# Reciprocal and sigmoid by exp and log on ScalarE, six instead of eight pairs of experts weighed there, loads over two queues, a new order

## The chip, the cores and the metric

The kernel runs on one Trainium2 chip, the same program on its 8 cores, each with one of the 8 sequences of the batch (1024 tokens of 128 channels, float32). The cores exchange nothing. The time is the device time of the slowest core in microseconds.

A core has five engines that work side by side and are ordered by semaphores alone: TensorE (PE) multiplies matrices into PSUM, VectorE (DVE) and ScalarE (ACT) read PSUM and SBUF, GpSimd (POOL) reads SBUF, and SyncE (SP) issues transfers. Each serves its own instructions strictly in the order in which they were written.

## The reference

For every token x: a mixture of experts (half of it added to x), an attention-like recurrence over the time, and the same mixture again.

```python
x = x + 0.5 * ffn(layernorm(x))
x = x + attn(layernorm(x))
x = x + 0.5 * ffn(layernorm(x))

# ffn, 8 experts, the best 2 weigh:
scores = xf @ gate_w + gate_b                 # comb: the two best scores, else 0
h  = maximum(einsum('nd,edh->neh', xf, w1) + b1, 0)
eo = einsum('neh,ehd->ned', h, w2) + b2
out = einsum('ne,ned->nd', comb, eo)

# attn, x_sh is x shifted by one token:
key, value = (x * tm + x_sh * (1 - tm) for tm in (tmk, tmv))
receptance = sigmoid(x * tmr + x_sh * (1 - tmr))
k, v, r = key @ Wk.T, value @ Wv.T, receptance @ Wr.T
q  = maximum(u + k_t, w)                      # scan over t
e1 = exp(-w - q);  e2 = exp(u + k_t - q)
a = e1 * a + e2 * v_t;  b = e1 * b + e2;  wkv_t = a / b
return (wkv * r) @ Wo.T + bo
```

## The kernel before

**Units and pairs.** A core's 1024 tokens are four units of 256 (two tiles of 128). The eight experts are four pairs. A step of the mixtures is numbered j = 0 to 31: mixture f (0 or 1), unit u, pair p, with j = 16 f + 4 u + p. For each j, `up` multiplies the turned, normalized tokens by the pair's w1 (three products each, as the high and low parts of both are used), `relu` takes the bank to SBUF on ScalarE with the bias b1, and `down` multiplies by w2 into one of two output banks O. Then the outputs are weighed with `comb` and added. For most pairs VectorE does that: `sum` (`weigh_and_sum`, L680 to L705) is four instructions of 128 columns that read the bank, multiply by the expert's weight and add to the running sum, one after another for each tile. For the pairs in `SCALED` (L32) ScalarE does the weighing: `wa` (L486 to L498) is four scaled copies from the bank to SBUF, then GpSimd adds the two halves (`fold`, L428) and adds the result to x (`join`, L434), on which the first sum of the unit starts (`xb`, L670). SCALED lists pairs for each mixture and unit: 5, 8, 9, 12, 13 in mixture 0 and 16, 20, 24 in mixture 1.

**The recurrence.** For a unit, `diff` and the three `mix` steps form key, value and receptance inputs; `kv` multiplies by Wk and Wv; `dec` (L545) makes e1 and e2 in four activations (two Relu, two Exp); `scanB` and `ev`, `scanA` run the two scans on VectorE; `rcp0` and `rcp1` (L746) invert b in two halves with VectorE's reciprocal; `wkv` or `wkvP` multiplies a by that, on VectorE for unit 0 and on GpSimd for the others. The sigmoid is written as (1 + tanh(x/2)) / 2: one Tanh on ScalarE (`tanh`, L541), half of Wr as the weights (`wrh`, L753), and the row sum of the halved Wr (`rsum` on TensorE, `rsumC` on VectorE), which `wkvr` (L761) adds on the way from PSUM. Then `o` multiplies by Wo and `x2` adds it.

**Normalization.** `stat` and `mom` give mean and variance on VectorE, `rstd` is a power of -0.5 on GpSimd (L404 to L415), and `norm` is done on VectorE or, for the eight listed in `NORM_ON_ACT`, on ScalarE.

**Order.** One list, `ORDER` (L36 to L61), holds all steps of all engines. Each engine walks through it (`walk`, L356) and writes its own steps in that order, each with waits on semaphores for its inputs and for the bank that it fills. So the list sets each engine's queue, and a step that waits holds up everything behind it on its engine.

**Loads.** SyncE issues x of unit 0, w1 in three parts (pairs 0, 1 and 2 with 3), w2 whole, x of units 2 and 3 and the attention's weights (L368 to L376). ScalarE's queue issues `pack` (the vectors, the gate's weights and the biases), x of unit 1 and b2 (L475 to L480), behind a wait for the first GpSimd memsets. ScalarE's first activation is an Exp on a dummy column (L476).

Of the kernel before, what the change touches and what calls it, by code (L numbers as in the profile page):

```python
# [27 lines left out]
BUSY = {"ident": 5, "x": 0, "stats": 1, "moments": 2, "rstd": 1, "turn": 1}  # L28
# [42 lines left out]
def macaron_kernel(nc, x, packed, w1, w2, b2, att_w, out):  # L71
# [13 lines left out]
    def scaled(j):  # L85

        f, u, p = split(j)
        return p in SCALED[f][u]

    def summed(f, u):  # L90

        return [j for j in range((f * UNITS + u) * PAIRS, (f * UNITS + u + 1) * PAIRS) if not scaled(j)]
# [13 lines left out]
    def halves_inverted(u):  # L106
        return max(nth_of(("rcp0", "rcp1"), f"rcp{k}", u) for k in range(TILES))

# [4 lines left out]
        "AT": {"rsum": "rsumC", "kv": "ev", "r": "wkvr"},  # L113
# [10 lines left out]
    with ExitStack() as ctx:  # L124
# [26 lines left out]
        minus_half = sb("minus_half", [P, TILES])  # L151
        table_in = sb("table_in", [P, 1])
# [35 lines left out]
        r_half_w = sb("r_half_w", [P, P])  # L188
        r_ones = sb("r_ones", [P, 1])
        r_half_sum = sb("r_half_sum", [P, 1])  # L190
# [5 lines left out]
        B_ = sb("B_", [P, T])  # L196
        rcp = sb("rcp", [P, T])
# [12 lines left out]
        w2_in = sem("w2_in")  # L210
# [4 lines left out]
        zeroed = sem("zeroed")  # L215
        ident_made = sem("ident_made")
# [16 lines left out]
        rstd_made = {k: sem(f"rstd_made_{k}") for k in LN}  # L233
        neg_made = {k: sem(f"neg_made_{k}") for k in LN}
# [45 lines left out]
        b_made = sem("b_made")  # L280
        rcp_made = sem("rcp_made")
# [36 lines left out]
        def sums(j):  # L318

            f = split(j)[0]  # L320
            mine = [i for s, i in order if s == "sum" and split(i)[0] == f]
            return PAIR * TILES * mine.index(j)

        def o_emptied(j):
            if scaled(j):
                return scaled_made, nth("wa", j)
            return sum_step[split(j)[0]], sums(j) + PAIR * TILES

        def ffn_made(f, u):
# [18 lines left out]

        def normed(k, u):
            return (normed_act[k] if (k, u) in NORM_ON_ACT else normed_dve[k]), norm_count(k, u)  # L350
# [10 lines left out]
        def load(queue, u):  # L361
            queue.dma_start(X0[:, here(u)], x_t[:, here(u)]).then_inc(x_in[u], 16)
# [3 lines left out]
        @block.sync  # L366
        def _(sp):
            load(sp, 0)  # L368
            for lo, hi in ((0, 1), (1, 2), (2, 4)):
                part = slice(lo * PAIR, hi * PAIR)  # L370
                started = sp.dma_start(w1_f[:, part], w1[:, part])
                started.then_inc(w1_in[lo], 16)
            sp.dma_start(w2_f[:], w2).then_inc(w2_in, 16)
            load(sp, 2)
            load(sp, 3)
            sp.dma_start(att_T[:], att_w).then_inc(att_in, 16)  # L376

            def store(u):
                made, steps = ffn_made(1, u)
                for c, t in enumerate(tiles(u)):  # L380
                    sp.wait_ge(made, steps - PAIR * (TILES - 1 - c))
                    sp.dma_start(out_t[:, t], OUT[:, t]).then_inc(out_done, 16)

            walk({"store": store})
            sp.wait_ge(out_done, 16 * TILES * UNITS)

        @block.gpsimd
        def _(pool):
            nc.gpsimd.memset(table_in[:], 0.0)
            nc.gpsimd.memset(minus_half[:], -0.5)  # L390
            nc.gpsimd.memset(r_ones[:], 1.0).then_inc(r_ones_set, 1)
# [12 lines left out]
            def rsqrt(k):  # L404
                def step(u):
                    n = nth(f"rstd{k}", u)
# [4 lines left out]
                    if (k, u) in NORM_ON_ACT:  # L411
                        mine = [n for s, n in order if s == f"rstd{k}" and (k, n) in NORM_ON_ACT]
                        pool.wait_ge(neg_made[k], nth(f"neg{k}", u))
                        pool.wait_ge(rstd_made[k], n)
                        nc.gpsimd.tensor_tensor(shift[k][:, here(u)], neg_mean[k][:, here(u)], rstd[k][:, here(u)], ALU.mult).then_inc(shift_made[k], 1)  # L415
                return step
# [17 lines left out]
            def join_pair(j):  # L434
                f, u, p = split(j)
                n = joined(f, u).index(j)
                pool.wait_ge(fold_made, nth("fold", j))
# [7 lines left out]
                nc.gpsimd.tensor_tensor(flat(XA[f][:, here(u)]), flat(onto[:, here(u)]), fold[:, s_slot(j)], ALU.add).then_inc(join_made, 1)  # L445
# [14 lines left out]
            def divide(u):  # L460
                pool.wait_ge(rcp_made, halves_inverted(u))
# [3 lines left out]
            def quotient(u):  # L465
                pool.wait_ge(b_made, nth("scanB", u))
                pool.wait_ge(a_made, nth("scanA", u))
                nc.gpsimd.tensor_tensor(wkv[:, toks(u)], A_[:, toks(u)], B_[:, toks(u)], ALU.divide).then_inc(wkv_made, 1)

            walk({"rstd0": rsqrt("0"), "rstdL": rsqrt("L"), "rstd1": rsqrt("1"), "x1b": add_bo, "zero": zero_split,  # L470
                  "cs0": split_weights(0), "cs1": split_weights(1), "fold": fold_pair, "join": join_pair, "diffP": difference, "wkvP": divide, "quot": quotient})

        @block.scalar
        def _(act):
            act.wait_ge(zeroed, 1)  # L475
            nc.scalar.activation(table_out[:], table_in[:], ACT.Exp)  # L476
            act.dma_start(pack[:], packed).then_inc(pack_in, 16)
            load(act, 1)
            act.wait_ge(b2_zeroed, 1)
# [471 lines left out]
```

## Time and profile before

| | us |
|---|---|
| median of 3 runs | 93.75 (92.93 to 96.1) |
| the profiled execution | 93.16 |
| its span on the slowest core, 5 | 91.3 |
| spans of the eight cores | 88.6 to 91.3 |
| TensorE busy (matmuls) | 79.6, 87% |
| VectorE busy | 74.6, 82% |
| ScalarE busy | 56.5, 62% |
| GpSimd busy | 38.4, 42% |

The span runs from the first to the last instruction of the profiled core; the time around it is 1.86 us. Busy shares are averages over the whole span: the first 5 us are loads, the last 20 us have other limits than the middle. Matmuls are pipelined, so a busy TensorE is not one at its peak. Idle time of an engine has a releaser, the instruction that ended it. [...]

### The profile page before, as it was taken

What the parts mean: (1) busy time and instruction counts of PE and PEld (TensorE: products, weight loads), DVE (VectorE), ACT (ScalarE), POOL (GpSimd) and SP (SyncE); (2) the same over time, 40 slices, a digit from 0 to 9 for tenths busy, and PEclk for the clock granted to TensorE, in tenths of its full rate; (3) what the DMA queues carried; (4) which work ended last, traced back from release to release, by engine and by line L of the source; (5) the groups of instructions that cost most, each with busy time, mean ns of one, the idle gap of its engine ahead of it and who ended that gap; (6) DMA issues with size and microseconds to landing.
All of it is one profiled execution on the core that took longest, in us unless ns stands there. A gap on an engine that the chain in (4) does not pass through costs nothing.

```text
span 91.3 us, 2024 instructions; the slowest of 8 cores (88.6 to 91.3 us)
## 1 busy us (share of the span) xinstructions
PE 79.6 (87%) x582; PEld 73.7 (81%) x582; DVE 74.6 (82%) x296; ACT 56.5 (62%) x159; POOL 38.4 (42%) x90
## 2 busy tenths in 40 slices
PE   2958999999999999998799896999989976699840
PEld 2947999999999998997568786899869966599640
DVE  0366482999589999999999899999999997965991
ACT  6013693676876699789829789397954491146300
POOL 6520437002770497058885358842830365010000
PEclk9997557999999999999999999999999999999996
DMA  1778600000000000000000000000000010002001
GB/s 37 121 205 270 228 0 0 0 4 7 0 0 4 0 7 4 0 0 0 4 0 7 0 0 0 0 0 0 29 29 0 7 36 29 0 0 65 0 0 57
DMA packets 3179, 2.62 MB, mean 29 GB/s; under 512 B 304, under 2 KB 2784, under 8 KB 3168
## 3 DMA queue, kind: packets, MB, share of 16 engines
q1 hardware_dynamic: 2688, 2.23, 7.9%
q10 hardware_dynamic: 480, 0.26, 1.9%
q8 instruction: 5, 0.08, 0.4%
q14 instruction: 6, 0.05, 0.2%
HBM read 1.96 MB, written 0.52 MB: 27 GB/s over the span
## 4 chain that ended last, share of the span: by engine, by line
DVE 30%; PE 29%; issue 15%; POOL 13%; ACT 5%; DMA 5%; DVEq 0%; POOLq 0%
DVE OUT L702 13%; PE O L879 9%; DMA pack<-packed 5%; PE Z L853 5%; PE Z L857 4%; PE Z L854 4%; POOL XA L445 3%; POOL fold L431 3%; PE TR L818 2%; POOL rstd_L L410 2%; DVE X L702 2%; DVE comb L666 2%; DVE XB L677 2%; POOL X1B L450 1%; ACT y_hi L519 1%
## 5 line engine op out<-in xcount | busy, mean ns | idle before, releaser
L879 PE MATMUL O<-w_f,H 128*128 128x128 f32 x252 | 34.3, 282 | 2.7 <-ACT S L496 1.5
L879 PEld LDWEIGHTS O<-w_f,H 128*128 128x128 f32 x252 | 31.3, 195 | 4.4 <-issue 4.3
L534 ACT ACTIVATE H<-Z,pack 128x256 f32<-128x256 f32 x64 | 26.4, 477 | 11.7 <-PE Z L857 11.7
L853 PE MATMUL Z<-y_hi,w_hi 128*128 128x256 f32 x64 | 20.8, 325 | 0.3 <-ACT y_hi L519 0.2
L857 PE MATMUL Z<-y_lo,w_hi 128*128 128x256 f32 x64 | 19.4, 303 | 0.0
L854 PE MATMUL Z<-y_hi,w_lo 128*128 128x256 f32 x64 | 18.8, 294 | 0.0
L853 PEld LDWEIGHTS Z<-y_hi,w_hi 128*128 128x128 f32 x64 | 13.1, 204 | 1.1 <-ACT y_hi L519 1.1
L857 PEld LDWEIGHTS Z<-y_lo,w_hi 128*128 128x128 f32 x64 | 13.1, 204 | 0.6 <-DVE y_lo L631 0.5
L854 PEld LDWEIGHTS Z<-y_hi,w_lo 128*128 128x128 f32 x64 | 13.1, 205 | 0.0
L702 DVE SCALAR_TENSOR_TENSOR OUT<-O,comb,OUT 128x128 f32<-128x128 f32 x42 | 12.6, 344 | 0.6
L702 DVE SCALAR_TENSOR_TENSOR X<-O,comb,X 128x128 f32<-128x128 f32 x36 | 10.2, 342 | 0.2
L496 ACT ACTIVATE S<-O,comb 128x128 f32<-128x128 f32 x32 | 9.1, 373 | 1.9 <-DVE comb L666 1.8
L423 POOL CAST comb_split<-comb 128x32 fp32r<-128x32 f32 x8 | 1.8, 226 | 16.6 <-DVE comb L666 16.6
L431 POOL TENSOR_TENSOR fold<-S 128x256 f32<-128x256 f32 x8 | 6.0, 750 | 5.7 <-ACT S L496 5.5
L519 ACT ACTIVATE y_hi<-TR 128x256 fp32r<-128x256 f32 x8 | 3.1, 384 | 7.0 <-PE TR L818 7.0
L750 DVE RECIPROCAL rcp<-B_ 128x128 f32<-128x128 f32 x8 | 7.2, 928 | 0.0
L410 POOL TENSOR_TENSOR rstd<-var_eps,minus_half 128x2 f32<-128x2 f32 x8 | 6.2, 774 | 0.7
L818 PE MATMUL TR<-ident,Y 128*128 128x128 f32 x16 | 3.3, 286 | 3.0 <-DVE Y L623 2.4
L800 PE MATMUL O<-ident 128*128 128x128 f32 x20 | 4.3, 382 | 1.7 <-POOL ident L394 1.6
L598 DVE BATCH_NORM_STATS2 st<-X 128x6 f32<-128x128 f32 x16 | 3.7, 280 | 2.2 <-DMA X<-x 2.2
L800 PEld LDWEIGHTS O<-ident 128*128 128x128 f32 x20 | 3.9, 287 | 1.9 <-POOL ident L394 1.6
L818 PEld LDWEIGHTS TR<-ident,Y 128*128 128x128 f32 x16 | 1.8, 140 | 4.0 <-DVE Y L623 2.8
(100 smaller groups left out, 141.7 us busy)
## 6 DMA issues: line engine op xcount, KB each, us to landing
w_f<-w SPq DMA_DIRECT2D x1, 512.0 KB, 7.4
out<-OUT SPq DMA_DIRECT2D x8, 64.0 KB, 1.6
X<-x SPq DMA_DIRECT2D x3, 128.0 KB, 7.2
w_f<-w SPq DMA_DIRECT2D x2, 128.0 KB, 4.8
w_f<-w SPq DMA_DIRECT2D x1, 256.0 KB, 6.6
att_T<-att_w SPq DMA_DIRECT2D x1, 256.0 KB, 6.9
X<-x ACTq DMA_DIRECT2D x1, 128.0 KB, 5.1
pack<-packed ACTq DMA_DIRECT2D x1, 78.5 KB, 4.3
```

The costliest lines, as they stand in the source:

```text
L410: nc.gpsimd.tensor_tensor(rstd[k][:, here(u)], var_eps[k][:, here(u)], minus_half[:], ALU.pow).then_inc(rstd_made[k], 1)
L431: nc.gpsimd.tensor_tensor(fold[:, n % S_RING], S[:, n % S_RING, 0:UNIT], S[:, n % S_RING, UNIT:2 * UNIT], ALU.add).then_inc(fold_made, 1)
L496: last = nc.scalar.activation(S[:, n % S_RING, at:at + P], o_bank(j)[:, at:at + P], ACT.Copy, scale=comb[f][:, u * TILES + c, e:e + 1])
L534: last = nc.scalar.activation(h_slot(j)[:, toks(k)], z_bank(j)[:, toks(k)], ACT.Relu, bias=b1_col[:, e:e + 1])
L702: nc.vector.scalar_tensor_tensor(out=dst[:, t], in0=out_bank(j, c)[:, k * UNIT + c * P:k * UNIT + (c + 1) * P], scalar=comb[f][:, t, e:e + ...
L750: nc.vector.reciprocal(rcp[:, n], B_[:, n]).then_inc(rcp_made, 1)
L800: nc.tensor.matmul(O[0][:, 0:P], ident[:], ident[:], start=True, stop=True)
L818: last = nc.tensor.transpose(TR[:, c * P:(c + 1) * P], Y[k][:, n], ident[:])
L853: nc.tensor.matmul(z, w1_hi[:, e], y_hi[f][:, toks(u)], start=True, stop=False)
L854: nc.tensor.matmul(z, w1_lo[:, e], y_hi[f][:, toks(u)], start=False, stop=False)
L857: last = nc.tensor.matmul(z, w1_hi[:, e], y_lo[f][:, toks(u)], start=False, stop=True)
L879: last = nc.tensor.matmul(out_bank(j, c)[:, at:at + P], h_slot(j)[:, at:at + P], w2_f[:, PAIR * p + k], start=True, stop=True)
```

## The change

The sigmoid becomes exp(-ln(1 + exp(-x))), three activations on ScalarE: `sgE` (Exp), `sgL` (Ln with a bias column of ones), `sgX` (Exp). The tanh, the halving of Wr, the row sum's matmul and its copy are gone; Wr is used as loaded, and `wkvr` is a plain multiply. The reciprocal of b becomes exp(-ln b): `lnB` (Ln) and `rcp` (Exp) on ScalarE, 256 columns each, and both reciprocal steps on VectorE are gone. SCALED now lists experts, not pairs, so that one expert of a pair could be weighed on ScalarE alone (`halves`); the lists written have whole pairs only: 5, 8, 9, 12, 16 and 20. w2 comes in two halves, each with its semaphore, w1's first part and x of unit 2 go out on ScalarE's queue, w1's first part ahead of everything else there. The waits for free banks move ahead of the other waits of a TensorE step. `RSTD_ON_ACT` and `FILL` are new switches, both empty. ORDER is written anew.

```diff
-SCALED = (((), (1,), (0, 1), (0, 1)), ((0,), (0,), (0,), ()))
+FILL = {}
+SYNC_LOADS = ('x.0', 'w1.11', 'w1.23', 'w2.01', 'w2.23', 'x.3', 'att')
+ACT_LOADS = ('w1.00', 'pack', 'x.1', 'x.2', 'b2')
+SCALED = (((), (2, 3), (0, 1, 2, 3), (0, 1)), ((0, 1), (0, 1), (), ()))
+RSTD_ON_ACT = []
 ORDER = """
...
+zero.1 zero.0 stat0.0 mom0.0 rstd0.0 gatew.0 w1hi.0 norm0.0 w1lo.0 yT0.0 vectors.0 hi0.0 lo0.0 w1hi.1 up.0 w1lo.1
...
+mix_v.0 down.7 cs0.2 wa.8 mix_k.0 mix_r.0 kv.0 sum.7 sgE.0 fold.8 sgL.0 down.9 dec.0 join.8 statL.1 up.14 momL.1
+x1b.1 cT0.2 wa.9 up.15 rstdL.1 scanB.0 up.13 ev.0 lnB.0 scanA.0 sgX.0 rcp.0 r.0 cC0.2 relu.15 wkv.0 bias0.2 fold.9
+wkvr.0 relu.14 negL.1 o.0 join.9 normL.1 down.10 x2.0 xb0.2 relu.13 stat1.0 y2T.1 score0.3 mom1.0 y2.1 sum.10
+down.11 diffP.1 rstd1.0 mix_r.1 down.12 mix_k.1 sgE.1 mix_v.1 sgL.1 neg1.0 sum.11 kv.1 norm1.0 sc0.3 dec.1 x1b.2
+yT1.0 statL.2 down.13 best0.3 momL.2 comb0.3 cs0.3 hi1.0 ev.1 wa.12 rstdL.2 lo1.0 scanB.1 up.16 sgX.1 scanA.1
+score1.0 lnB.1 relu.16 r.1 negL.2 fold.12 sc1.0 up.19 best1.0 rcp.1 comb1.0 normL.2 wkvP.1 cT0.3 down.16 cC0.3
+join.12 wkvr.1 bias0.3 o.1 wa.16 cs1.0 xb0.3 up.17 sum.13 relu.19 up.18 fold.16 x2.1 relu.17 down.14 join.16 stat1.1
+relu.18 mom1.1 y2T.2 rstd1.1 down.15 sum.14 y2.2 cT1.0 neg1.1 sum.15 down.17 cC1.0 diffP.2 norm1.1 bias1.0 mix_r.2
+down.18 mix_v.2 sgE.2 mix_k.2 sgL.2 yT1.1 x1b.3 statL.3 kv.2 hi1.1 xb1.0 sgX.2 momL.3 lo1.1 rstdL.3 sum.17 dec.2
+score1.1 up.20 negL.3 sc1.1 down.19 sum.18 relu.20 up.23 normL.3 scanB.2 down.20 ev.2 lnB.2 best1.1 scanA.2 rcp.2
+y2T.3 up.21 relu.23 comb1.1 wkvP.2 sum.19 r.2 y2.3 relu.21 up.22 diffP.3 wkvr.2 store.0 wa.20 cs1.1 mix_v.3 o.2
+mix_r.3 down.21 mix_k.3 relu.22 x2.2 fold.20 cT1.1 sgE.3 kv.3 stat1.2 cC1.1 join.20 sgL.3 mom1.2 neg1.2 bias1.1
+rstd1.2 down.22 dec.3 xb1.1 sum.21 norm1.2 scanB.3 ev.3 sgX.3 yT1.2 lnB.3 scanA.3 down.23 hi1.2 rcp.3 lo1.2 r.3
+wkvP.3 sum.22 score1.2 up.24 wkvr.3 sc1.2 o.3 relu.24 best1.2 up.27 x2.3 comb1.2 up.25 stat1.3 relu.27 cs1.2 mom1.3
...
+    def halves(j):
+        f, u, p = split(j)
+        return [k for k in range(PAIR) if PAIR * p + k in SCALED[f][u]]
...
@@ scalar
+            load(act, ACT_LOADS[0])
             act.wait_ge(zeroed, 1)
             nc.scalar.activation(table_out[:], table_in[:], ACT.Exp)
-            act.dma_start(pack[:], packed).then_inc(pack_in, 16)
-            load(act, 1)
...
+            for what in ACT_LOADS[1:]:
+                load(act, what)
...
-            def receptance(u):
+            def sigmoid_exp(u):
                 act.wait_ge(mix_made["r"], nth("mix_r", u))
-                nc.scalar.activation(rec[:, toks(u)], mixed_in["r"][:, toks(u)], ACT.Tanh, scale=0.5).then_inc(rec_made, 1)
+                nc.scalar.activation(rec_log[:, toks(u)], mixed_in["r"][:, toks(u)], ACT.Exp, scale=-1.0).then_inc(rec_exp_made, 1)
+            def sigmoid_log(u):
...
+                act.wait_ge(rec_exp_made, nth("sgE", u))
+                nc.scalar.activation(rec_log[:, toks(u)], rec_log[:, toks(u)], ACT.Ln, bias=one_col[:, 0:1]).then_inc(rec_log_made, 1)
+            def sigmoid(u):
+                act.wait_ge(rec_log_made, nth("sgL", u))
+                nc.scalar.activation(rec[:, toks(u)], rec_log[:, toks(u)], ACT.Exp, scale=-1.0).then_inc(rec_made, 1)
+            def denominator_log(u):
+                act.wait_ge(b_made, nth("scanB", u))
+                nc.scalar.activation(log_b[:, toks(u)], B_[:, toks(u)], ACT.Ln).then_inc(log_b_made, 1)
+            def reciprocal(u):
+                act.wait_ge(log_b_made, nth("lnB", u))
+                nc.scalar.activation(rcp[:, toks(u)], log_b[:, toks(u)], ACT.Exp, scale=-1.0).then_inc(rcp_made, 1)
...
@@ vector
-            def reciprocal(k):
-                def step(u):
-                    dve.wait_ge(b_made, nth("scanB", u))
-                    n = slice(u * UNIT + k * P, u * UNIT + (k + 1) * P)
-                    nc.vector.reciprocal(rcp[:, n], B_[:, n]).then_inc(rcp_made, 1)
...
-                nc.vector.scalar_tensor_tensor(out=wkvr[:, toks(u)], in0=AT_K, scalar=r_half_sum[:, 0:1], in1=wkv[:, toks(u)],
-                                               op0=ALU.add, op1=ALU.mult).then_inc(wkvr_made, 1)
+                nc.vector.tensor_tensor(wkvr[:, toks(u)], AT_K, wkv[:, toks(u)], ALU.mult).then_inc(wkvr_made, 1)
```

## Rows read from the trace of the kernel before

**Rows 1.** The cores: span, then mean granted clock of TensorE.

```profile
core 2: 90.7 us, clock 0.981
...
core 4: 88.6 us, clock 1.000
core 5: 91.3 us, clock 0.955
```

**Rows 2.** Windows of TensorE: busy us (instructions), granted clock, transfer share, GB/s.

```profile
6.00:8.00 2.00, 1.22 (x7) 0.99 0.70 172
8.00:10.00 2.00, 2.00 (x10) 0.50 0.99 347
```

**Rows 3.** Windows: length, then busy PE, PEld, DVE, ACT, POOL, clock, transfers.

```profile
30.00:40.00 10.00, 9.79 (x81) 9.46 (x80) 9.75 (x34) 8.55 (x26) 5.43 (x10) 1.00 0.01 2
40.00:50.00 10.00, 8.86 (x62) 7.27 (x61) 10.00 (x34) 7.71 (x25) 7.43 (x15) 1.00 0.01 2
50.00:60.00 10.00, 8.86 (x68) 7.96 (x66) 9.48 (x35) 7.48 (x23) 6.41 (x13) 1.00 0.00 0
60.00:70.00 10.00, 9.49 (x73) 8.55 (x71) 9.67 (x38) 7.30 (x22) 3.99 (x8) 1.00 0.04 13
```

**Rows 4.** Windows: first decays to last Tanh, and the tail after the last reciprocal.

```profile
32.00:65.80 33.80, 31.13 (x236) 28.05 (x234) 32.78 (x121) 27.67 (x81) 21.16 (x41) 1.00 0.00 1
...
71.25:91.30 20.05, 14.26 (x114) 13.14 (x114) 14.86 (x61) 7.04 (x21) 4.00 (x9) 0.97 0.08 22
```

**Rows 5.** VectorE in order of time: start, us, line, operation, names, shapes, count.

```profile
34.51 1.75 DVE L750 RECIPROCAL rcp<-B_ 128x128 f32<-128x128 f32 x2
36.22 0.43 DVE L677 TENSOR_TENSOR XB<-SM,XA 128x256 f32<-128x256 f32 x1
...
40.49 1.12 DVE L702 SCALAR_TENSOR_TENSOR X<-O,comb,X 128x128 f32<-128x128 f32 x4
41.53 0.41 DVE L772 TENSOR_TENSOR X<-TR,X1B 128x256 f32<-128x256 f32 x1
...
70.32 0.94 DVE L750 RECIPROCAL rcp<-B_ 128x128 f32<-128x128 f32 x1
```

**Rows 6.** Groups by shape: count, then busy us, mean ns of one, idle before.

```profile
L496 ACT ACTIVATE S<-O,comb 128x128 f32<-128x128 f32 x32 | 9.1, 373 | 1.9 <-DVE comb L666 1.8
L750 DVE RECIPROCAL rcp<-B_ 128x128 f32<-128x128 f32 x8 | 7.2, 928 | 0.0
...
L476 ACT ACT_TABLE_LOAD x1 | 1.3, 1283 | 0.7 <-PEq L943 0.7
...
L755 DVE TENSOR_SCALAR r_half_w<-att_T 128x128 f32<-128x128 f32 x1 | 0.2, 193 | 0.0
...
L759 DVE COPY r_half_sum<-AT 128x1 f32<-128x1 f32 x1 | 0.2, 159 | 1.7 <-PE AT L889 1.7
```

**Rows 7.** ScalarE in order of time, from the second-last step of the first decays.

```profile
32.74 0.42 ACT L554 ACTIVATE e<-e 128x256 f32<-128x256 f32 x1
33.05 0.50 ACT L556 ACTIVATE e<-e,neg_2w 128x256 f32<-128x256 f32 x1
33.45 1.14 ACT L496 ACTIVATE S<-O,comb 128x128 f32<-128x128 f32 x4
34.45 0.44 ACT L543 ACTIVATE mixed_r<-mixed_r 128x256 f32<-128x256 f32 x1
```

**Rows 8.** All engines in order of time, from the start (ACTq: ScalarE's transfer queue).

```profile
0.72 1.28 ACT L476 ACT_TABLE_LOAD   x1 [0.72 <-PEq L943]
...
1.06 0.42 ACTq L477 DMA_DIRECT2D pack<-packed  x1
...
2.02 0.20 ACT L476 ACTIVATE table_out<-table_in 128x1 f32<-128x1 f32 x1
...
5.39 0.16 DVE L580 TENSOR_TENSOR u_minus_w<-pack 128x1 f32<-128x1 f32 x1 [1.45 <-DMA pack<-packed]
...
5.77 0.42 ACT L502 ACTIVATE w_hi<-w_f 128x256 fp32r<-128x256 f32 x1 [3.55 <-DMA w_f<-w]
```

More of the change, by code:

```diff
@@ L61 @@
+up.26 sum.23 rstd1.3 relu.25 cT1.2 down.24 cC1.2 relu.26 store.1 norm1.3 bias1.2 yT1.3 xb1.2 down.25 hi1.3 lo1.3
+sum.24 score1.3 up.31 sc1.3 up.28 best1.3 comb1.3 down.26 sum.25 relu.28 cs1.3 up.29 relu.31 sum.26 cT1.3 down.27
+relu.29 cC1.3 down.28 sum.27 bias1.3 up.30 xb1.3 store.2 sum.28 down.29 relu.30 down.30 sum.29 sum.30 down.31 sum.31
+store.3
 """
@@ L83, in split @@
         return j // (UNITS * PAIRS), j // PAIRS % UNITS, j % PAIRS
+    def halves(j):
+        f, u, p = split(j)
+        return [k for k in range(PAIR) if PAIR * p + k in SCALED[f][u]]
     def scaled(j):
-        f, u, p = split(j)
-        return p in SCALED[f][u]
+        return len(halves(j)) > 0
     def summed(f, u):
-        return [j for j in range((f * UNITS + u) * PAIRS, (f * UNITS + u + 1) * PAIRS) if not scaled(j)]
+        return [j for j in range((f * UNITS + u) * PAIRS, (f * UNITS + u + 1) * PAIRS) if len(halves(j)) < PAIR]
     def joined(f, u):
@@ L209, in macaron_kernel @@
         w1_in = [sem(f"w1_in{p}") for p in range(PAIRS)]
-        w2_in = sem("w2_in")
+        w2_in = [sem(f"w2_in{p}") for p in range(PAIRS)]
         pack_in = sem("pack_in")
@@ L347, in freed, with rstd_ready @@
             return EMPTIED_BY[by], nth(by, k)
+        def rstd_ready(k, u):
+            if (k, u) in RSTD_ON_ACT:
+                return rstd_act_made[k], nth(f"rsA{k}", u)
+            return rstd_made[k], [n for s, n in order if s == f"rstd{k}" and (k, n) not in RSTD_ON_ACT].index(u) + 1
         def normed(k, u):
@@ L359, in walk, with load, piece @@
                     steps[name](i)
-        def load(queue, u):
-            queue.dma_start(X0[:, here(u)], x_t[:, here(u)]).then_inc(x_in[u], 16)
+        def load(queue, what):
+            name, _, which = what.partition(".")
+            if name == "x":
+                u = int(which)
+                queue.dma_start(X0[:, here(u)], x_t[:, here(u)]).then_inc(x_in[u], 16)
+            elif name in ("w1", "w2"):
+                a, b = int(which[0]), int(which[1])
+                part = slice(a * PAIR, (b + 1) * PAIR)
+                to, of, landed = {"w1": (w1_f, w1, w1_in), "w2": (w2_f, w2, w2_in)}[name]
+                queue.dma_start(to[:, part], of[:, part]).then_inc(landed[a], 16)
+            elif name == "pack":
+                queue.dma_start(pack[:], packed).then_inc(pack_in, 16)
+            elif name == "att":
+                queue.dma_start(att_T[:], att_w).then_inc(att_in, 16)
+            elif name == "b2":
+                queue.wait_ge(b2_zeroed, 1)
+                queue.dma_start(b2_f[0:SPLITS * TILES * E], b2).then_inc(b2_in, 16)
+        def piece(name, p):
+            parts = [w.partition(".")[2] for w in SYNC_LOADS + ACT_LOADS if w.startswith(name + ".")]
+            return [int(w[0]) for w in parts if int(w[0]) <= p <= int(w[1])][0]
         block = ctx.enter_context(nc.Block())
@@ L367, in _ @@
         def _(sp):
[L368 to L376, printed above, removed]
+            for what in SYNC_LOADS:
+                load(sp, what)
             def store(u):
@@ L405, in step @@
                 def step(u):
-                    n = nth(f"rstd{k}", u)
+                    if (k, u) in RSTD_ON_ACT:
+                        return
+                    n = [n for s, n in order if s == f"rstd{k}" and (k, n) not in RSTD_ON_ACT].index(u) + 1
                     pool.wait_ge(moments[k], nth(f"mom{k}", u))
@@ L491, in scale_outputs @@
                 if n >= S_RING:
-                    act.wait_ge(fold_made, nth("fold", s_uses[n - S_RING]))
-                for k in range(PAIR):
+                    act.wait_ge(*s_free(s_uses[n - S_RING]))
+                for k in halves(j):
                     for c in range(TILES):
@@ L508, in step @@
                         return
-                    mine = [n for s, n in order if s == f"rstd{k}" and (k, n) in NORM_ON_ACT]
+                    mine = [n for s, n in order if s == f"shift{k}" or s == f"rstd{k}" and (k, n) in NORM_ON_ACT and (k, n) not in RSTD_ON_ACT]
                     act.wait_ge(shift_made[k], mine.index(u) + 1)
@@ L778, in _ @@
                 steps |= {f"lo{f}": low(f), f"sc{f}": scores(f), f"best{f}": best_scores(f), f"comb{f}": combine(f)}
-            steps |= {f"mix_{m}": mix(m) for m in "kvr"} | {f"rcp{k}": reciprocal(k) for k in range(TILES)}
+            steps |= {f"mix_{m}": mix(m) for m in "kvr"}
             steps |= {"sum": weigh_and_sum, "xb0": add_bias(0, X0), "xb1": add_bias(1, X2),
```

197 lines of the change are left out of this document (104 added, 93 removed).

## The prediction

> **What bounds the kernel now.** I read the cores first [rows 1]: the spans go from 88.6 us (core 4) over 90.7 (core 2) to 91.3, core 5, the one profiled. [...] The execution took 93.16 us, 1.86 more than its span, and stands 0.6% under the median of the runs, 93.75.
>
> Then the busy time by tens of microseconds [rows 3]. From 30 to 70 us VectorE is busy 9.75, 10.00, 9.48 and 9.67 of 10: it is the bound of the middle. TensorE is close behind (9.79, 8.86, 8.86, 9.49; 37.0 of 40). ScalarE has 8.55, 7.71, 7.48, 7.30: 31.0 of 40. After 70 us VectorE and TensorE take turns, and the chain ends in the weighed sums on VectorE.
>
> ScalarE is where the change puts its work, so the stretch from its first decays to its last Tanh matters, 32.0 to 65.8 us: busy 27.67 of 33.80, idle 6.1 [rows 4]. It serves its steps in the order written, so whatever is put into that stretch delays the Relus behind it, and with them the second products, the sums and the next unit's scan.
>
> **The change, part by part.**
>
> *Divisions leave VectorE.* Two reciprocals of 128 columns lie at 34.51 to 36.22 us, 1.71 us a unit [rows 5], eight of 928 ns in all [rows 6]: 4 x 1.71 = 6.8 us less. The halving of Wr and the copy of its row sum go as well, 193 and 159 ns: 0.35 us [rows 6]. The receptance's multiply keeps its size and its PSUM operand; I leave it at what it was.
>
> *Two pairs come back.* Counted by expert, the new SCALED holds pairs 5, 8, 9, 12, 16 and 20 whole; 13 and 24 return. Four weighed sums begin at 40.49 and the next step at 41.53 [rows 5]: 1.04 us a pair, 2.1 us more on VectorE. ScalarE loses two times four scalings, some 1.0 us each (33.45 to 34.45 [rows 7]); GpSimd loses two folds and two joins, on an engine that is never full.
>
> Together VectorE has 6.8 + 0.35 - 2.1 = 5.1 us less. TensorE's own idle in the middle is 3.0 us, so 3 to 5.1 us is what this can bring.
>
> *Functions arrive on ScalarE.* Per unit: Exp, Ln, Exp for the sigmoid in place of one Tanh, Ln and Exp for the reciprocal, a net four instructions, sixteen in all. An Exp that starts at 32.74 is followed by the next at 33.05 [rows 7]: 0.31 us; one with a bias column, as the Ln of 1 + e has it, holds the engine for 0.40, from 33.05 to 33.45. That is 12 x 0.31 + 4 x 0.40 = 5.3 us. Between the first sigmoid Exp and the last reciprocal Exp the new order also has norm1.2 and hi1.2 (three instructions, 1.1 us by the same two spacings) and lacks wa.13 (1.0 us): 5.4 us net. By itself this would fit into the 6.1 us idle.
>
> *The tables.* This is the term that decides. The trace shows one table load, 1283 ns [rows 6], and it stands directly in front of the first Exp [rows 8]; Copy, Relu, Identity and Tanh have run on what it brought. The new kernel is the first with Ln, and nothing in its code names a set. Two cases: what is loaded for Exp has no Ln and what is loaded for Ln has no Exp, or one set carries both. No row tells them apart. I take the first: the one load is put where the next function needs it, the function then known is Exp alone, and a kernel that wants a particular set would have to say so. Read by the new order, the sequence is then: unit 0: E, L, E, L, E; unit 1: E, L, E, E, L, E; unit 2: E, L, E, E, L, E; unit 3 as unit 1, the decays being Exp too. Each Ln costs a load, and each first Exp after one costs another: 8 + 8 = 16 loads, 16 x 1.283 = 20.5 us. Where activations follow each other one hides 0.11 us of the next (0.42 long, next after 0.31); a load between them ends that, up to 16 x 0.1 = 1.6 us. Lower bound of the term: nothing, if one set carries both. Upper: 22.1 us, unless a load also empties the engine; here the first activation starts 0.02 us after the load, but nothing ran before it.
>
> [...]
>
> *Loads.* The first w1 piece goes out on ScalarE's queue first, pack second. Before, pack was issued at 1.06 and VectorE's first use of it was at 5.39 [rows 8], and the first normalization stands behind it. One issue of 0.42 us ahead of it costs up to 0.42; the three vectors (the first 0.16 us), now moved behind the normalization, give about as much back. w1 itself, awaited until 5.77, may come earlier. Bounds -0.5 to +0.5, taken as nothing. w2 in halves, x.2 on the other queue and att, still last, have more slack than this: the wait of 3.55 us for w1 is the long wait for a load on ScalarE.
>
> **The sum.** ScalarE's stretch starts at 32 us as before. Its work: 27.7 + 5.4 + 20.5 + 1.6 = 55.2 us. Idle of 0 (VectorE and TensorE now wait for ScalarE, and a load can be done ahead of a wait, as the first was at 0.72 us, while the issue of pack, behind the same wait as its activation, came at 1.06 [rows 8]) to 6.1; I take 3. So the last reciprocal ends at 32 + 58 = 90 us. From the end of the last reciprocal (71.26 us) to the end were 20.0 us [rows 4, 5]; the new tail has ten sum steps where the old had eight, 2.1 us more, and a scan of 0.65 less in front; VectorE was idle 5 us in that tail, so 20.5. Span 110.5, and with 1.9 us around it 112.4: **112 us**. Low: no idle, tail 18.5: 107.5. High: idle 6.1, tail 22, one or two clock stretches like core 5's at 2.7 us each: 121. Longer pauses of TensorE make those likelier.
>
> **Rivals.**
>
> *One set for both* (the other side). Place: the first Exp, or the first Ln, picks a set with both; price: one or two loads, one of them in the start as now. It decides as soon as fewer than some three loads fall into the middle. Then the gain is 3 to 5.1 us: 88.1 to 90.2, with 89.5 likeliest since TensorE would bound at once. For it: Tanh and Exp did share a load. Against: only that no line asks for it. [...] Chance 0.12.
>
> *Each switch empties the engine and costs about twice the load.* If what a load needs around it costs as much again as the load, ScalarE's stretch holds 20.5 us more: 133. Nothing in the trace for it but that nothing was ahead of the only load. Chance 0.05.
>
> *Loads hidden.* If waits in front of the Lns (for the mix, the scan) cover half of the loads, ScalarE's term falls by 8 x 1.3 = 10 us, and of VectorE's relief some 4 us show: about 98. Against it: idle is 6.1 us in the whole stretch, and most of it stands before Relus, copies and normalizations. Chance 0.05.
>
> **Chances and range.** The forecast has 0.78. The range 105 to 122 holds nearly all of that (0.75) and some of the two neighbours; the two far cases are left out. A difference under 2% can't be told from none here. Faster: the one-set rival less its slowest end, 0.11. Same: 0.02. Slower: 0.87.
>
> **What would show it.** In the changed profile: seventeen ACT_TABLE_LOADs of about 1.28 us, ScalarE busy near 81 us (56.5 + 16 x 0.42 - 8 x 0.373 + 20.5) and at nine tenths from 32 to 90 us; VectorE at about 70 us of 110 and idle behind ScalarE; no reciprocal on it; the last rcp near 90 us. Wrong if there is one load: then ScalarE is busy near 60 us and TensorE, not VectorE, is the fullest in the middle. Wrong in size if activations behind a load start late, or if TensorE's granted clock is at 0.5 for more than a few microseconds.

## The result, and the profile after

The changed kernel takes 116.79 us (median of 4 runs, 116.53 to 117.36) against 94.31 for the kernel before in the same measurements: a ratio of 1.250, interval 1.237 to 1.264, slower. All ratios here leave out the executions that fell into a slower state of the chip, so 1.250 is not the quotient of the two medians. The forecast was 112, range 105 to 122. The profiled execution took 116.85 us, its span on core 5 is 114.9, the longest, with core 2's.

The windows first: ScalarE's stretch from the first sigmoid Exp to the end of the last reciprocal Exp, and the tail. Columns as in [rows 3].

```profile
33.75:93.45 59.70, 42.13 (x259) 37.41 (x258) 35.64 (x133) 54.66 (x112) 20.52 (x42) 0.86 0.01 3
93.45:114.90 21.45, 17.26 (x126) 16.09 (x125) 15.22 (x63) 7.21 (x19) 2.53 (x7) 0.90 0.07 19
```

Against [rows 4] the stretch has grown from 33.8 to 59.7 us, and ScalarE is busy for 54.66 of it; VectorE, full before, for 35.64. Over the whole span ScalarE is busy for 81.1 us and VectorE for 71.5. The groups by shape say with what (count, busy us, mean ns):

```profile
L602 ACT ACT_TABLE_LOAD x4 | 5.1, 1283 | 0.1
L611 ACT ACT_TABLE_LOAD x4 | 5.1, 1283 | 0.1
...
L641 ACT ACT_TABLE_LOAD x3 | 3.8, 1283 | 0.1
L615 ACT ACT_TABLE_LOAD x3 | 3.8, 1283 | 0.1
...
L606 ACT ACT_TABLE_LOAD x2 | 2.6, 1283 | 0.0
...
L530 ACT ACT_TABLE_LOAD x1 | 1.3, 1283 | 1.2 <-PEq L1022 1.2
```

Sixteen loads beside the first: 4 ahead of the sigmoid's Ln, 4 ahead of the denominator's, 8 ahead of the Exp that follows. ScalarE in order of time, unit 0:

```profile
33.75 0.42 ACT L596 ACTIVATE rec_log<-mixed_r 128x256 f32<-128x256 f32 x1
34.24 1.28 ACT L602 ACT_TABLE_LOAD   x1
35.53 0.51 ACT L602 ACTIVATE rec_log<-rec_log,one_col 128x256 f32<-128x256 f32 x1
35.95 0.46 ACT L638 ACTIVATE e<-AT,w_minus_u 128x256 f32<-128x256 f32 x1
36.31 0.46 ACT L639 ACTIVATE e<-AT,u_minus_w 128x256 f32<-128x256 f32 x1
36.79 1.28 ACT L641 ACT_TABLE_LOAD   x1
38.09 0.42 ACT L641 ACTIVATE e<-e 128x256 f32<-128x256 f32 x1
```

Two Exps in a row start 0.31 us apart [rows 7]; here Exp and Ln, with a load between, start 1.78 apart, which makes this switch 1.47 us. At the same place of units 1 and 2 they start 1.73 apart:

```profile
50.40 0.42 ACT L596 ACTIVATE rec_log<-mixed_r 128x256 f32<-128x256 f32 x1 [1.24 <-DVE mixed_r L807]
50.83 1.28 ACT L602 ACT_TABLE_LOAD   x1
52.13 0.51 ACT L602 ACTIVATE rec_log<-rec_log,one_col 128x256 f32<-128x256 f32 x1
```

So a switch costs 1.42 to 1.47 us: the load, and 0.14 to 0.19 for the overlap that is gone. The activation begins 0.01 or 0.02 us after each of the sixteen loads. TensorE's windows (start and end, length, busy with the count of matmuls, granted clock, transfers) show its clock after a wait:

```profile
42.00:44.00 2.00, 0.46 (x1) 0.61 0.00 0
44.00:46.00 2.00, 1.53 (x6) 0.50 0.00 0
46.00:48.00 2.00, 2.00 (x11) 0.50 0.01 4
48.00:50.00 2.00, 2.00 (x14) 0.68 0.00 0
50.00:52.00 2.00, 2.00 (x16) 1.00 0.00 0
```

It had waited 5.83 us for the sigmoid of unit 0 (the wait stands in brackets below) and came back at a granted clock of 0.50; its mean clock is 0.90 to 0.92 on all cores.

```profile
43.54 1.19 PE L980 MATMUL AT<-mixed_r,att_T 128*128 128x256 f32 x2 [5.83 <-ACT mixed_r L606]
```

And the start is later (VectorE and ScalarE in order of time; in brackets the wait):

```profile
1.26 0.43 ACTq L403 DMA_DIRECT2D pack<-packed  x1
...
4.47 0.49 DVE L687 BATCH_NORM_STATS2 st<-X 128x6 f32<-128x128 f32 x2 [3.62 <-DMA X<-x]
...
7.76 0.17 DVE L656 CAST gate_pair<-pack 128x8 fp32r<-128x8 f32 x1 [2.40 <-DMA pack<-packed]
```

On core 5 pack was issued 0.20 us later than before and used 2.37 us later than in [rows 8]; on the eight cores it was used 0.7 to 3.3 us later than on the same core before. The load of x of unit 0, issued at 0.73 us on SyncE's queue in both kernels, was used at 4.47 us instead of 3.06. So what lies ahead on pack's own queue is not all of the delay.

### The profile page after: what moved, and what is told of

Read it like the earlier page. It is cut to its first block, busy times and chain, and to the rows that moved or that the text cites. A ratio compares the mean times of both kernels' runs of the same rounds, so it can differ in the third digit from the quotient of the medians.

```text
span 114.9 us, 2037 instructions; the slowest of 8 cores (111.3 to 114.9 us)
## 1 busy us (share of the span) xinstructions
PE 88.7 (77%) x580; PEld 81.3 (71%) x580; DVE 71.5 (62%) x294; ACT 81.1 (71%) x183; POOL 34.1 (30%) x87
## 4 chain that ended last, share of the span: by engine, by line
PE 31%; ACT 23%; DVE 19%; issue 14%; DMA 6%; POOL 3%; ACTq 0%; DVEq 0%; POOLq 0%
PE O L961 10%; DVE X L792 6%; DMA pack<-packed 6%; DVE OUT L792 5%; PE Z L934 5%; PE Z L935 4%; PE Z L938 4%; ACT H L586 4%; ACT L602 3%; ACT L611 2%; PE TR L896 2%; PE TR L987 2%; ACT S L548 2%; PE AT L980 2%; ACT rec_log L602 1%
## 5 line engine op out<-in xcount | busy, mean ns | idle before, releaser
L961 PE MATMUL O<-w_f,H 128*128 128x128 f32 x252 | 36.0, 291 | 1.2 <-ACT H L586 0.5
L961 PEld LDWEIGHTS O<-w_f,H 128*128 128x128 f32 x252 | 32.9, 204 | 2.5 <-DVE OUT L792 0.9
L934 PE MATMUL Z<-y_hi,w_hi 128*128 128x256 f32 x64 | 22.3, 349 | 1.9 <-ACT y_hi L571 1.8
L935 PE MATMUL Z<-y_hi,w_lo 128*128 128x256 f32 x64 | 19.8, 310 | 0.0
L792 DVE SCALAR_TENSOR_TENSOR OUT<-O,comb,OUT 128x128 f32<-128x128 f32 x46 | 13.8, 345 | 1.2 <-PE O L961 0.5
L792 DVE SCALAR_TENSOR_TENSOR X<-O,comb,X 128x128 f32<-128x128 f32 x40 | 11.4, 343 | 0.6 <-DVE X L792 0.5
L980 PE MATMUL AT<-mixed_r,att_T 128*128 128x256 f32 x8 | 4.0, 604 | 5.8 <-ACT mixed_r L606 5.8
L548 ACT ACTIVATE S<-O,comb 128x128 f32<-128x128 f32 x24 | 6.9, 375 | 1.9 <-PE O L961 1.5
L521 POOL TENSOR_TENSOR wkv<-A_,rcp 128x256 f32<-128x256 f32 x3 | 2.2, 725 | 17.0 <-ACT rcp L615 17.0
L980 PEld LDWEIGHTS AT<-mixed_r,att_T 128*128 128x128 f32 x8 | 1.9, 291 | 6.0 <-issue 6.0
## 6 DMA issues: line engine op xcount, KB each, us to landing
pack<-packed ACTq DMA_DIRECT2D x1, 78.5 KB, 6.5
```

The source lines that it names most:

```text
L548: last = nc.scalar.activation(S[:, n % S_RING, at:at + P], o_bank(j)[:, at:at + P], ACT.Copy, scale=comb[f][:, u * TILES + c, e:e + 1])
L792: nc.vector.scalar_tensor_tensor(out=dst[:, t], in0=out_bank(j, c)[:, k * UNIT + c * P:k * UNIT + (c + 1) * P], scalar=comb[f][:, t, e:e + ...
L934: nc.tensor.matmul(z, w1_hi[:, e], y_hi[f][:, toks(u)], start=True, stop=False)
L935: nc.tensor.matmul(z, w1_lo[:, e], y_hi[f][:, toks(u)], start=False, stop=False)
L961: last = nc.tensor.matmul(out_bank(j, c)[:, at:at + P], h_slot(j)[:, at:at + P], w2_f[:, PAIR * p + k], start=True, stop=True)
L980: nc.tensor.matmul(AT_K, att_T[:, 2], rec[:, toks(u)], start=True, stop=True).then_inc(r_full, 1)
```

## The experiments

Each was timed in three rounds; ratios are to the kernel before, measured beside it (medians of 93.3 to 94.5 us).

**one_set.** The changed kernel with one load written out ahead of everything on ScalarE, of a set that the code names.

```diff
             load(act, ACT_LOADS[0])
+            nc.scalar.preload_act_table_set("natural_log_exp_and_others")
```

> The changed kernel with one table load written ahead of everything on ScalarE, of the set that holds Exp and Ln both; one load instead of seventeen, all else as changed. Theory T1, the sixteen loads are the whole loss: the rest of the change relieves VectorE and the time is 88 to 90.5 us, below the kernel before. Rival T2, the five dependent activations and the new order are slow by themselves and the loads are a part: 95 to 105 us. Rival T3, TensorE's lower clock is a cost of its own, independent of the loads: the granted clock stays near 0.9 and the time is above 95 us.

95.83 us, ratio 1.036 (1.024 to 1.048), clock 0.996 to 1.000. Both functions run on that set: the page of core 5 has 21 Exps and 8 Lns, and the groups have one load left, at the line of the call:

```profile
L529 ACT ACT_TABLE_LOAD x1 | 1.3, 1283 | 1.2 <-PEq L1023 1.2
```

The sixteen loads are worth 21.0 us of 116.8, 1.31 each. The clock comes back without them, so whatever the lower clock costs is in these 21.0. But T1 expected 88 to 90.5. The rest of the change does not speed the kernel up; it costs 3.6% by itself.

**reload16.** The same set loaded again at each of the sixteen places.

```diff
                 act.wait_ge(rec_exp_made, nth("sgE", u))
+                nc.scalar.preload_act_table_set("natural_log_exp_and_others")
                 nc.scalar.activation(rec_log[...], ACT.Ln, ...)
...   (and at lnB, and at dec, sgX or rcp of the same units as in the changed kernel)
```

> As one_set, but with a load of that same set written at each of the sixteen places where the changed kernel switches. No switch of set any more, only the loads. T1 by duration: a load costs the same whichever set it brings, so 116.8 us within 1%. Rival T1b, a load of the set already there is cheap, or the cost lay in switching between two sets: near one_set's time.

117.41 us, 0.5% from the changed kernel. Two of the groups, the loads ahead of the Lns, at the same 1283 ns though nothing changes with them:

```profile
L603 ACT ACT_TABLE_LOAD x4 | 5.1, 1283 | 0.1
L615 ACT ACT_TABLE_LOAD x4 | 5.1, 1283 | 0.1
```

So it is the load's time on ScalarE that costs, 117.41 us with one named set against 116.79 with none named; a change of set, or another Exp or Ln that it could bring, adds nothing that shows.

**reload8.** Only the loads at the two Lns of each unit.

> one_set with eight loads of that same set instead of reload16's sixteen, at the first Ln of each sigmoid and at each Ln of the denominator; order and functions as in one_set (95.8) and reload16 (117.4). If the loads add up one by one: 95.8 + 8 x 1.35 = 106.6 (105 to 108). If the first few are taken up by ScalarE's idle time and the rest are paid in full: 101 to 104. If they cost most early and little later, as in eight_loads: 110 or more.

Four executions took 106.04, 107.92, 107.93 and 108.07 us; only the first is one that the ratios would use, so there is no ratio and no interval. By it the first eight loads cost 10.2 us, 1.3 each, and the other eight, up to reload16, 11.4, 1.4 each; by the median of 107.93 it is 1.5 and 1.2. Either way about linear, and above the 101 to 104 of the theory in which ScalarE's idle time takes up the first ones.

**eight_loads.** No set named, as in the changed kernel, with the order edited so that a unit's Lns stand together; the page has eight loads of 1283 ns beside the first.

```diff
-... sgE.0 fold.8 sgL.0 down.9 dec.0 ... ev.0 lnB.0 scanA.0 sgX.0 rcp.0
+... sgE.0 fold.8 down.9 dec.0 ... ev.0 sgL.0 lnB.0 sgX.0 scanA.0 rcp.0   (units 1 to 3 alike)
```

> The changed kernel with the order edited so that the two Lns of a unit stand together (sgL directly ahead of lnB, sgX directly behind it): eight switches instead of sixteen, chosen automatically, nothing else changed. T1: each load costs about 1.4 to 1.5 us of the time, so 116.8 less 8 x 1.45 = 105 us (102 to 107), and half of the way to one_set. Rival: only the first load of each unit is on the critical chain, and the time stays above 112 us, as the sigmoid now comes later.

113.50 us, ratio 1.230 (1.214 to 1.246). Half of the loads, 3.3 us gained of 21; T1's 102 to 107 missed. ScalarE in order of time, unit 0:

```profile
36.31 1.28 ACT L606 ACT_TABLE_LOAD   x1
37.61 0.51 ACT L606 ACTIVATE rec_log<-rec_log,one_col 128x256 f32<-128x256 f32 x1
38.02 0.40 ACT L615 ACTIVATE log_b<-B_ 128x256 f32<-128x256 f32 x1
38.44 1.28 ACT L610 ACT_TABLE_LOAD   x1
```

With as many loads reload8 is 5.6 us faster by the medians, 7.5 by its 106.04: there the sigmoid's Ln stands early in the order, here it stands behind the scan, next to that of the denominator. So the place of the steps costs beside the number of the loads, as the rival had it, and the time is above its bound of 112. Its reason, that only the first load of a unit counts, does not fit reload8 and reload16; which step pays for the later sigmoid was not separated.

**before_reload16.** The kernel before with sixteen loads of one named set, on which its Tanhs and Exps run with no load beside these and the first, four a unit: ahead of the Tanh, of the first Exp of `dec`, and two bare ones at the places of the reciprocal's halves. Its first load, ahead of the dummy Exp, is written out too.

```diff
...   (the same call ahead of the Tanh and of the first Exp of the decays)
+            def reload(u):
+                nc.scalar.preload_act_table_set("exp_and_others")
-            walk({"w1hi": w1_high, ...
+            walk({"rcp0": reload, "rcp1": reload, "w1hi": w1_high, ...
```

> The kernel before, its order, functions and transfers untouched, with sixteen loads of the set that it has anyway added on ScalarE: one ahead of each Tanh, one ahead of the first Exp of each unit's decays, and one at the place of each half of the reciprocal, four a unit. Theory T1, a load's time on ScalarE is what costs, wherever the order comes from: some 20 us, 112 to 116. Rival: the old order has ScalarE idle 6.1 us in that stretch and loads without a dependent activation behind them hide there: 105 to 110.

115.81 us, ratio 1.245 (1.235 to 1.255): 22.5 us on 93.33. In another order, with other functions, sixteen loads cost 1.4 us each, against 1.3 in the changed kernel. That is more than their own 20.5 us, so the eight with no function behind them that needs them did not hide either. TensorE's granted clock fell here too, to 0.85 to 0.92; what that adds is not separated.

**old_order.** The functions are new, with one set; the order, the transfers' queues and the eight pairs are those of before. As it is built from the changed kernel, pack is issued ahead of ScalarE's first wait, and the waits for free banks stand first in TensorE's steps.

> The kernel before in its order, its loads and its eight pairs on ScalarE, with nothing of the change but the functions: sigmoid and reciprocal by Exp and Ln on ScalarE, one load of the set with both. The two reciprocal steps are replaced in place by Ln and Exp, the Tanh by Exp, Ln, Exp in a row. Theory A: the functions carry the gain, as VectorE loses 6.8 us of reciprocals: 88.5 to 91 us, like one_set. Theory B: the new order carries it: 92 to 95 us, like the kernel before, as an order written for other durations stalls.

98.72 us, ratio 1.065 (1.050 to 1.080): slower than either theory had it. VectorE has lost its reciprocals, and still the kernel loses. VectorE's waits on core 6, the slowest (who waited for whom: us, times, longest):

```profile
DVE y_lo L725 <- ACT y_hi L576: 6.2, 4, 3.0
DVE XB L771 <- PE SM L951: 5.9, 2, 3.5
```

On core 5 of the kernel before, the same two waits were 0.6 and 1.1 us. VectorE now waits for ScalarE's copy and for the bias product. A part of the loss may be TensorE's clock: core 6 was granted 0.941. Core 0 kept 1.000 and spans 92.5 us, against 89.0 before, so at the full clock the old order with these functions loses 3.5 us. The new order, which also weighs two pairs fewer on ScalarE, does better: 94.26 us in one_set_old_loads instead of 98.72, and 90.3 instead of 92.5 on core 0. How much of that is the order and how much the two pairs was not separated.

**one_set_old_loads.** one_set with the transfers of before.

```diff
+SYNC_LOADS = ('x.0', 'w1.00', 'w1.11', 'w1.23', 'w2.03', 'x.2', 'x.3', 'att')
+ACT_LOADS = ('pack', 'x.1', 'b2')
```

> one_set with the transfers issued as in the kernel before: pack first on ScalarE's queue, then x of unit 1 and b2; w1's first part, w2 whole and x of unit 2 on SyncE's. In one_set VectorE's first use of pack was at 8.31 us against 5.39 before, and TensorE's first product for Z at 10.41 against 7.45. Theory L: the new loads cost the start 1.6 to 3.0 us; the time falls from 95.8 to 93 to 94 us, level with the kernel before. Rival: the late start is taken up again by the middle, where TensorE and VectorE wait for each other, and the time stays within 0.5 us of 95.8.

94.26 us, ratio 1.015 (1.008 to 1.022). VectorE has pack early again, here on core 1, 4.5 to 4.8 us on all cores (pack is issued at 0.72 us, ahead of ScalarE's first wait):

```profile
4.74 0.14 DVE L657 CAST gate_pair<-pack 128x8 fp32r<-128x8 f32 x1
```

TensorE's first product for Z starts at 7.6 to 8.3 us on the eight cores, against 8.0 to 10.4 in one_set. That is worth 1.6 us by the medians; the two ratios' intervals lie just apart, one ending at 1.022 and the other beginning at 1.024.

The cores of this execution show something beside it. On cores 1, 4 and 7 TensorE runs its first products slowly, and these cores span 92.1 to 93.1 us, the other five 90.2 to 90.9. TensorE from 12 to 14 us on cores 0 and 1 (columns as for TensorE above), then a product of 256 columns early and later on core 1:

```profile
12.00:14.00 2.00, 2.00 (x20) 1.00 0.00 0
12.00:14.00 2.00, 1.95 (x9) 1.00 0.01 5
```

```profile
9.30 0.41 PE L936 MATMUL Z<-y_hi,w_lo 128*128 128x256 f32 x1
...
16.64 0.28 PE L936 MATMUL Z<-y_hi,w_lo 128*128 128x256 f32 x1
```

0.41 us is what such a product takes on core 5 of the kernel before, where the row gives a granted clock of 0.50:

```profile
8.46 0.41 PE L854 MATMUL Z<-y_hi,w_lo 128*128 128x256 f32 x1
```

On core 1 the row gives 1.00 in that stretch, so the column of the granted clock does not show it. In the kernel before only core 5 starts this way, in one_set six of eight cores do (92.7 to 94.0 us, the two others 90.6 and 91.7). The slowest core is one of these in all three executions, so some 2 us of each of these spans hang on it (an estimate from the cores beside it), and the difference between these spans does not come from it. Core 0, which starts fast here and before, spans 90.3 us against 89.0: the rest of the change still loses.

**before_new_loads.** The kernel before with only the new transfers.

> The kernel before with only its transfers issued in the new order and on the new queues (w1's first part ahead of pack and then x of units 1 and 2 on ScalarE's, the others on SyncE's, w2 in halves). Theory L: slower by 1.6 to 3.0 us, 95 to 96.5 us. Rival: no change.

95.78 us, ratio 1.015 (0.993 to 1.036): inside the 95 to 96.5 expected, but by its interval no difference is shown. The trace shows the delay itself, on core 5: the gate's weights from pack cast at 8.24 us and a first Z product at 10.33, against 5.60 and 7.45 before. On the eight cores the first Z product starts at 8.3 to 10.3 us, against 6.8 to 7.5.

**spare_recip.** one_set_old_loads with the eight reciprocals put back on VectorE as well, unused.

```diff
+            def spare_reciprocals(u):
+                dve.wait_ge(b_made, nth("scanB", u))
+                for k in range(TILES):
+                    nc.vector.reciprocal(spare[:, n], B_[:, n])      # n: half k of unit u
...
+                      "ev": weigh_values, "lnB": spare_reciprocals,
```

> one_set_old_loads (94.3) with the eight reciprocals of 128 columns put back on VectorE, at the place of each lnB, their results unused; the Ln and Exp on ScalarE go on giving the reciprocal. VectorE has 7.2 us more to do. Theory: VectorE has slack there, since TensorE and the longer way over ScalarE took over, and the relief that the change brings is hidden: 94.3 to 96.5. Rival: VectorE still bounds, the relief is real and something else eats it: 99 to 101.

101.77 us, ratio 1.085 (1.069 to 1.100). The executions that the ratio uses, 100.5 and 101.22 us, are 6.6 us above one_set_old_loads, for 7.2 us of work. My theory falls: a microsecond of VectorE's in that place still costs most of a microsecond of the kernel. That makes it likely that taking the reciprocals away was worth about as much, and that something took it back; the run itself shows only what adding them costs. Windows on core 0, which starts fast in both: 0 to 30 and 30 to 70 us of the kernel before, then of one_set_old_loads:

```profile
0.00:30.00 30.00, 27.48 (x201) 26.26 (x202) 21.97 (x103) 18.94 (x51) 12.35 (x39) 1.00 0.24 67
30.00:70.00 40.00, 36.97 (x279) 33.30 (x279) 38.86 (x138) 31.04 (x90) 22.36 (x44) 1.00 0.02 5
```

```profile
0.00:30.00 30.00, 27.02 (x196) 25.29 (x196) 20.20 (x98) 18.68 (x52) 11.23 (x38) 1.00 0.25 67
30.00:70.00 40.00, 35.57 (x260) 31.82 (x261) 34.81 (x134) 33.66 (x98) 21.74 (x44) 1.00 0.02 5
```

From 30 to 70 us VectorE is busy 4.1 us less, has done no more (134 for 138 instructions), and TensorE 19 matmuls fewer: the relief has turned into idle time. VectorE is also busy 1.8 us less in the first 30 us, and the new functions cannot be the reason for that, as the first of them on this core starts at 30.36 us. Over the whole span, VectorE's work is 4.4 us less and the span 1.3 us longer. The waits from 30 us on are short and many (core 1):

```profile
DVE X L845 <- PE TR L988: 1.1, 2, 0.8
DVE y_lo L721 <- ACT y_hi L572: 0.9, 2, 0.7
DVE XB L767 <- POOL XA L503: 0.8, 2, 0.6
DVE wkvr L840 <- POOL wkv L521: 0.6, 1, 0.6
DVE B_ L833 <- ACT e L644: 0.6, 1, 0.6
```

**pair24.** one_set_old_loads with pair 24 on ScalarE again.

> one_set_old_loads with pair 24 weighed on ScalarE again (wa.24 behind down.24, fold.24 and join.24 behind mom1.3, sum.24 gone). From the last x2 to the end core 0 took 16.8 us before and 18.9 in one_set. Theory: the four weighed sums put back into the tail are part of that: 93.3 us, 1.0 less. Rival: the tail is bound by TensorE and by the chain through xb1.2, which now waits for the join: 94.3 or above.

96.32 us, ratio 1.034 (1.024 to 1.045), the rival's side. VectorE waits for the join (core 2, the slowest):

```profile
77.87 0.42 DVE L771 TENSOR_TENSOR XB<-SM,XA 128x256 f32<-128x256 f32 x1 [2.36 <-POOL XA L507]
```

At this place in this order the return of pair 24 to VectorE is a gain, not a cost.

**fill and fill2.** The changed kernel with products that nobody reads put into TensorE's waits, to keep it busy.

```diff
-FILL = {}
+FILL = {'r.0': 18, 'yT1.0': 3, 'up.16': 6, 'o.2': 7, 'yT1.2': 14}   # fill
+FILL = {'r.0': 7, 'yT1.0': 2, 'up.16': 3, 'o.2': 5, 'yT1.2': 8}     # fill2
```

> The changed kernel, its sixteen switches untouched, with idle products written into five of TensorE's waits (FILL: 18 ahead of r.0, 3 ahead of yT1.0, 6 ahead of up.16, 7 ahead of o.2, 14 ahead of yT1.2; about 0.22 us each, all shorter than the waits of 5.8, 1.4, 1.8, 2.3 and 4.2 us there). Theory T3, the lower clock is a cost of its own: the granted clock returns from 0.90 to 0.97 or more and the time falls by 1.5 to 4 us to 113 to 115.3. Rival T1: ScalarE's queue sets the time whatever TensorE's clock is: 116.8 within 1 us.

> As fill, with shorter fillings (7 ahead of r.0, 2, 3, 5 and 8): in fill those ahead of r.0 began only when the bank was free, at 40.8 us, and ran to 46.5, past the time at which the input was there, so the 121.3 us of that run say nothing of the clock. If the clock has a cost of its own: 113 to 115.5 with a granted clock above 0.93. If ScalarE's queue alone sets the time: 116.8 within 1 us. Above 118: the fillings still stand in the way.

121.31 us (1.294, 1.279 to 1.310) and 117.99 us (1.269, 1.248 to 1.290); fill fits neither theory, fill2 lies 1.2 us above the changed kernel. In fill the filling ran past its wait, and the product for unit 0's receptance, at 43.54 us in the changed kernel, started at 46.48:

```profile
40.76 5.89 PE L873 MATMUL AT<-ident 128*128 128x128 f32 x36 [2.29 <-DVE ev L823]
46.48 0.60 PE L980 MATMUL AT<-mixed_r,att_T 128*128 128x256 f32 x2
```

fill2 raised the mean granted clock, which was 0.90 to 0.92, to between 0.93 and 0.97 on the cores of its profiled execution, and gained nothing. That fits ScalarE's queue setting the time, but the fillings may have cost what the clock gave; what the lower clock costs by itself stays open.

## Why the prediction held, point by point

- **The tables, the deciding term.** Right: sixteen loads of 1283 ns at the places read out of the new order, seventeen in all; sixteen were worth 21.0 us (one_set), where the sum had 22.1 less what idle time would hide. ScalarE's 81.1 us and VectorE's 71.5 are the 81 and 70 that the prediction named as signs.
- **The overlap lost around a load.** Taken as 0.1 us each, measured 0.14 to 0.19: some 2.3 instead of 1.6 us.
- **ScalarE's work and idle time.** Predicted 55.2 us of work and 3 idle, 58; measured 59.7, of it 54.66 busy and 5.0 not busy, in which the lost overlap counts. The reason given for small idle was half wrong: every load is followed by its activation within 0.02 us, so none was done while its activation had to wait. The 3 us of idle were a choice between 0 and 6.1 and not worked out, so that this term fits is in part luck.
- **The start.** This step failed: the new transfers were "taken as nothing", with bounds of -0.5 to +0.5. The stretch began at 33.75 us, not 32, and VectorE had pack 2.4 us later than before on the same core. I had counted one issue of 0.42 us ahead of pack and no more; the issue moved by 0.20 us, but the time from issue to landing rose from 4.3 to 6.5 us, and x of unit 0 came 1.4 us later with no change of its own. With the old transfers one_set is 1.6 us faster (one_set_old_loads).
- **The tail.** 20.5 predicted, 21.45 measured. Start, stretch and tail together are the 4.4 us between 110.5 and 114.9.
- **The rival's price.** "88.1 to 90.2" for one set was wrong: 95.83. The relief of VectorE was sized by the busy time taken away and bounded by TensorE's idle, and nothing was put against it. The work did go (70.3 us instead of 74.7 on core 0). But one_set_old_loads is 1.3 us longer there, so VectorE has 5.7 us more idle time: 4.1 between 30 and 70 us, where it waits on a chain with more links on ScalarE, and 1.8 ahead of 30 us, before any new function has run. On top come the new transfers. Which link or which part of the new order gives back how much was not separated and stays open; old_order, with the same functions in the old order and two more pairs on ScalarE, loses more.
- **The rivals' mechanisms.** An emptying as costly as the load did not happen: the activation starts 0.01 or 0.02 us behind the load, and the switch costs 1.42 to 1.47 us. Loads hidden in idle time did not happen either: sixteen cost 21.0 us for 20.5 us of loads. One set for both did exist: 21 Exps and 8 Lns ran on one load of 1283 ns where the code names the set (one_set). With no set named the kernel loaded anew at each of the sixteen changes between Ln and Exp, and the one-set rival did not come about.
- **TensorE's clock** was named as a risk on the high side, and as a sign of a wrong size if it stood at 0.5 for more than a few microseconds. It did (0.50 from 44 to 48 us in unit 0 alone), and its mean fell to 0.90. No run shows the 2.7 us that the upper end of the range puts on such a stretch ([rows 2] have one): it is core 5 less core 4 in [rows 1], an estimate. The runs show the clock, 0.90 to 0.92 in the changed kernel and 0.996 to 1.000 in one_set, but not its price, which fill and fill2 could not isolate.

## What to carry to other kernels

Count the table loads of a changed function by walking ScalarE's order: with no set named this kernel had one at each of sixteen changes between Exp and Ln. And name the set by hand where one serves all: here that line is worth 21 us. Here a load cost its 1.28 us even though ScalarE was busy for only 62% of the span before, as its queue fed steps that the other engines waited for. Work moved off a full engine does not pay by itself: here 4.4 us of work left VectorE, and it stood idle 5.7 us more. And compare core with the same core and look at how long one product takes: on core 1 of one_set_old_loads it was 0.41 us at the start and 0.28 later, under a granted clock of 1.00 both times.

## What the runs showed of the hardware

Loads of a table set that was already there took the full 1283 ns each, sixteen in reload16 and sixteen in before_reload16. In the changed kernel none of the sixteen loads started before the activation ahead of it had ended: it follows 0.07 us behind it at 34.24 and 0.01 to 0.03 at the fifteen others. A transfer of 78.5 KB issued behind one of 128 KB on the same queue was used 6.5 us after its issue instead of 4.3 (pack on core 5), and one issued at an unchanged time on the other queue 3.7 instead of 2.3 us after it (x of unit 0). TensorE's products of 256 columns took 0.41 us or more from 8.6 to 13.4 us on core 1 of one_set_old_loads, and 0.28 from 16.6 us on, with a granted clock of 1.00 in the rows throughout.
